# A two-layer graph network on one core: group loops written out, with constant waits and addresses

### What is the reference?

```python
h = relu(layernorm(x))
t = h @ W_node + b_node                       # layer 0
norm = (rsqrt(deg_send)[src] * rsqrt(deg_recv)[dst])[:, None]
msgs = norm * relu(t[src] + edge_attr @ W_edge + b_edge)
agg = segment_sum(msgs, dst) + relu(t + root_emb) / deg_recv[:, None]
x = x + relu(agg)
h = relu(layernorm(x))                        # layer 1
fh = h * nrm                                  # nrm = max(in_degree, 1) ** -0.5
agg = segment_sum(fh[src], dst) * nrm
o = concat([h, agg], 1) @ weight + bias
x = x + o / sqrt(sum(o * o, axis=1))
```

### What does the change do?

`rounds` now steps through all groups with a plain Python loop, so that every engine's code is written out and group numbers, wait values and addresses are constants. The old form is kept under the name `looped` for two calls that stand in a branch for inputs that break the kernel's assumptions on order.

```diff
         def rounds(eng, step, lag):
 
+            for s in range(GROUPS + lag):
+                step(s // U, s % U)
+
+        def looped(eng, step, lag):
+
             full = GROUPS // U
             for i in range(PEEL):
                 for u in range(U):
                     step(i, u)
             with eng.Fori(PEEL, full) as i:
                 for u in range(U):
                     step(i, u)
             for s in range(full * U, GROUPS + lag):
                 step(s // U, s % U)
...
-                rounds(dve, receive_step, 0)
+                looped(dve, receive_step, 0)
...
-                rounds(pe, receive_step, 0)
+                looped(pe, receive_step, 0)
```

### What does the profiler show before the change?

How to read it: one execution, slowest core, us unless ns; L and a number is a source line. 1 busy time by engine, 2 the same in 40 slices (tenths; PEclk the granted TensorE clock), 3 DMA queues, 4 the chain that set the end, 5 groups by cost and what they waited for, 6 DMA issues and landing times.

```text
span 1528.3 us, 41081 instructions
## 1 busy us (share of the span) xinstructions
PE 1283.5 (84%) x8866; PEld 1037.9 (68%) x8867; DVE 1165.6 (76%) x4329; ACT 922.4 (60%) x3289; POOL 983.4 (64%) x1278
## 2 busy tenths in 40 slices
PE   7999699994988777877768778179998998988987
PEld 4555577772766555655556556179988888888987
DVE  7777767668588777787778778448887788778887
ACT  0000477771577766676667667446776677677776
POOL 0000699996777777766667660277777777777771
PEclk9999799997999999998999999579999999999999
DMA  4000498883799888988889887415555555555553
GB/s 119 0 0 0 140 287 281 281 261 108 226 306 278 267 263 262 285 262 248 247 269 276 247 247 236 158 51 148 160 150 149 147 153 146 146 149 144 156 146 109
DMA packets 267774, 286.92 MB, mean 188 GB/s; under 512 B 27227, under 2 KB 179654, under 8 KB 267658
## 3 DMA queue, kind: packets, MB, share of 16 engines
q1 hardware_dynamic: 148490, 131.12, 29.4%
q10 hardware_dynamic: 94080, 102.99, 19.5%
q0 software_dynamic: 25088, 51.63, 14.0%
HBM read 182.66 MB, written 102.96 MB: 187 GB/s over the span
## 4 chain that ended last, share of the span: by engine, by line
PE 28%; DVE 22%; POOL 20%; issue 20%; DVEq 4%; DMA 3%; ACT 1%; ACTq 1%; SPq 0%; POOLq 0%
POOL ring L626 12%; PE bank L292 9%; POOL h L644 8%; PE bank L1048 7%; PE bank L1092 7%; DVE v L911 5%; DVE bnst L934 4%; DVE x L925 4%; DMA ring<-table,src_use 3%; DVE pick L859 2%; DVEq L852 1%; PE bank L1170 1%; DVE mv L896 1%; PE bank L1172 1%; DVE scales L892 1%
## 5 line engine op out<-in xcount | busy, mean ns | idle before, releaser
L1092 PE MATMUL bank<-ring,pick 128*128 x3344 | 443.8, 289 | 181.1 <-DVE v L911 115.2
L1092 PEld LDWEIGHTS bank<-ring,pick 128*128 128x128 f32 x3344 | 413.9, 200 | 264.5 <-issue 263.9
L626 POOL DMA_INDIRECT ring<-table,src_use x392 | 397.9, 1015 | 184.0 <-issue 174.8
L626 POOL DMA_INDIRECT gath<-table,src_use x392 | 400.7, 1022 | 165.6 <-issue 119.6
L859 DVE TENSOR_TENSOR pick<-iota,rel 128x512 f32<-128x512 f32 x418 | 270.1, 690 | 195.4 <-PE bank L1092 144.6
L644 POOL TENSOR_SCALAR h<-xb,rs,nb 128x128 f32<-128x128 f32 x392 | 173.1, 454 | 164.9 <-DVE nb L762 164.8
L1251 ACT ACTIVATE q<-ya,scales 128x128 f32<-128x128 f32 x392 | 125.4, 390 | 168.9 <-DVE scales L892 166.3
L1311 ACT ACTIVATE agg<-bank,scales 128x128 f32<-128x128 f32 x392 | 112.1, 368 | 153.4 <-PE bank L1092 152.7
L1283 ACT ACTIVATE h<-x,bi,sc 128x128 f32<-128x128 f32 x392 | 161.4, 493 | 0.6 <-ACT h L1283 0.5
L1048 PE MATMUL bank<-w,hT 128*128 128x128 f32 x784 | 155.5, 280 | 7.1 <-issue 4.9
L1048 PE MATMUL bank<-w,aT 128*128 128x128 f32 x784 | 151.6, 275 | 0.0
(11 more groups left out here) (121 smaller groups left out, 2007.6 us busy)
## 6 DMA issues: line engine op xcount, KB each, us to landing
xb<-in_x SPq DMA_DIRECT2D x196, 256.0 KB, 4.5
table<-ya ACTq DMA_DIRECT2D x98, 258.0 KB, 3.7
ya<-table SPq DMA_DIRECT2D x98, 258.0 KB, 4.0
edge<-in_edgeT SPq DMA_DIRECT2D x98, 256.0 KB
x_dram<-x ACTq DMA_DIRECT2D x98, 256.0 KB, 2.9
table<-h ACTq DMA_DIRECT2D x98, 256.0 KB
xb<-x_dram SPq DMA_DIRECT2D x98, 256.0 KB
out<-x ACTq DMA_DIRECT2D x98, 256.0 KB
```

The lines of the kernel that those rows point to most:

```text
L626: pool.indirect_dma_start(out=dst, out_offset=None, in_=table, in_offset=bass.IndirectOffsetOnAxis(ap=col, axis=0)).then_inc(landed, 16)
L1092: return mm(out[:, j * apart:j * apart + w], pick[:, par, k * T + j, :], ring_flat[:, k * w:][:, bass.ds(place[j], w)], start=k == 0 and j ...
```

### What were the times without the change?

| quantity | value |
|---|---|
| median of 3 (lowest, highest) | 1530.5 us (1528.68, 1531.53) |
| profiled execution: time, span | 1530.37 us, 1528.3 us |
| TensorE, weight load | 1283.5 us (84%), 1037.9 us (68%) |
| VectorE | 1165.6 us (76%) |
| ScalarE | 922.4 us (60%) |
| GpSimd | 983.4 us (64%) |
| mean DMA rate | 188 GB/s |
| instruction transfers | 87 packets with 0.71 MB, 29 packets with 0.48 MB |
| chain that ended last | TensorE 28%, VectorE 22%, GpSimd 20%, "issue" 20%, VectorE's sequencer 4% |

### Faster or slower?

The kernel now needs 4.8% less time.

| | before | after |
|---|---|---|
| median (lowest, highest), us | 1531.0 (1528.7, 1532.3) | 1456.2 (1454.7, 1461.7) |
| ratio, 95% interval | | 0.9519 (0.9492 to 0.9547) |
| span of the profiled execution, us | 1528.3 | 1454.5 |

What follows compares the result with a forecast made beforehand. The prediction took VectorE's chain with its loop jumps to bound layer 0, the gain capped by gathers and DMA engines. It summed 1530.5 - 38 (layer 0) - 4 (layer 1) - 1 (rest) = 1487.5 us, between 1472 and 1508.

Steps and rivals of the forecast that it cites:

- A jump costs 4.9 us, nine cost 44 us, all on the path: VectorE's loop in layer 0: each jump back at a lap's end costs about 4.9 us, nine cost 44 us, removed when written out.
- Without the 43.6 us of waits GpSimd issues back to back and layer 0 can't shrink further: Layer 0's gathers: GpSimd's 43.6 us of waits for free buffers were taken as the cap on the gain.
- The cap: Layer 0: the limit that the gathers set on the gain, GpSimd's 43.6 us of waits for free buffers.
- Values in registers, put at nothing: VectorE's step in layer 0: no saving counted beyond the jumps; the reads of `third` and `place` stay.
- Two caps, 38 us for layer 0: Layer 0: gain capped by GpSimd's 43.6 us of waits and by DMA rate; 38 us counted after more code loading.
- second cap: Layer 0's DMA engines: at 295 in place of 264 GB/s a 48.5 us lap takes 43.4 us, saving 5.1 us.
- The small terms: Outside layer 0: 4 us saved in layer 1 and 1 us in the rest, with the node transform bound by GpSimd.
- The rival, straight code that runs dry while the DMA engines are full: Written-out code stalls an engine, two 4.9 us stalls for each of nine laps: 1574 us; chance of slower 0.04.

### Why the direction was right and the size too small

**The main cause is VectorE's loop in layer 0.** With that loop alone put back into the written-out kernel, the time was 1523.5 us; with that loop alone written out in the kernel before, 1468.9 us, where the kernel before took 1532.9 beside them; the whole change gives 1456.2 from 1531.0. Within it, the jumps at the ends of laps cost about 44 us and the values held in registers (group numbers, wait values, addresses) about 21 us more: with VectorE's loop in two laps, so one jump in place of nine, and the registers kept, the kernel took 1484.3 us, which is 39.2 us less than with nine jumps, or 4.9 us a jump; of the 26.2 us that remained to the written-out form, 4.9 belong to the jump that was left. This is the split with the jumps taken out first; constants with the jumps kept were not tried.

**"A jump costs 4.9 us, nine cost 44 us, all on the path": right.** Read from two waits in the chain at the end of one lap (2.83 and 2.06 us) and a row that counts nine of them, it came out at the same 4.9 us when eight of nine jumps were taken out. The Trainium skill, "Runtime: NRT & Kernel Launch", section "Instruction fetch mechanics", says that a taken branch to code outside the current window of two pages makes the engine fetch it by DMA before it goes on. The trace agrees as far as it goes: VectorE waits for no engine there, and with VectorE's layer alone written out the code loaded fell from 1.19 to 0.95 MB. That the waits are such fetches isn't seen directly.

**"Without the 43.6 us of waits GpSimd issues back to back and layer 0 can't shrink further": the step that failed.** The prediction took GpSimd's waits for free buffers in layer 0 as the most that the layer could gain. But these waits are not all that a slow VectorE costs. The buffers let the gathers run up to eight groups ahead, so when the last gather was issued the other engines were groups behind, and the layer went on for 64.7 us; in the written-out kernel it went on for 33.9 us. How far behind can be counted: each group takes two matrix instructions that add its gathered rows, and 12 of them ran after the last gather before the change and 2 after it, so six groups and one. Layer 0 shrank by 33.6 us while gathers ran and by 30.8 us behind them. That this backlog is apart from the waits shows with VectorE in two laps of 40 groups: GpSimd waited only 9.3 us for buffers, and yet that kernel saved 26 us less than the written-out one (48.6 against 74.8 us), with 65.4 us behind the last gather. The gathers do set a floor, and the page before held it: 392 gathers at 1.02 us and a gap of 0.30 us, 518 us (522.9 measured). To this comes the work behind the last gather, 33.9 us where only one group is left. The cap alone doesn't explain the miss, since the sum had no more than the 44 us of the jumps to cap; the rest is the next step.

**Values in registers, put at nothing: the other step that failed.** The prediction counted jumps and took the rest of the step as it was, with a remark that the reads of `third` (does a group need a third matrix) stay. But with the jumps gone, constants in place of registers brought another 21 us, 0.27 us for each of the 80 groups in the loop. The trace of the kernel before carried the sign of it. VectorE's waits in its layer 0 (440 to 930 us) have these rows, from the same view as the 33.3 us at the laps' ends:

```profile
DVE pick L859 <- issue: 38.1, 39, 2.5
...
DVE pick L859 <- PE bank L1092: 28.8, 42, 0.9
```

Together they are 66.9 us in 81 waits before `pick`. Nine of these, of 2.0 to 2.5 us, are the second waits of the jumps; the others make some 48 us, 0.67 us each, against 23.6 us in 82 waits, 0.29 us each, in the written-out kernel. The 21 us are what the layer gained, and VectorE's own step lost more than that. Its steps, from one `scales` to the next, show it: six steps of the first lap, with no jump among them, took 5.64 us each (462.29 to 496.15 us), and the same six written out 5.05 us each (457.44 to 487.74 us). The waits say the same: with the loop in two laps VectorE waited 0.40 us a group longer before `pick` (0.69 against 0.29) and 0.16 us before `scales`, 0.56 us together. About half of it became time, because the written-out VectorE is faster than the gathers, which take 5.34 us a group (522.9 / 98): from 440 to 870 us it waits 13.9 us for TensorE and 9.0 us for ScalarE instead. In the loop its steps without a jump took 5.47 us on average, slower than the gathers, so the backlog could not be worked off there even between jumps. That the read of `third` at a computed address is the larger part of the registers' cost is argued from the waits before `pick`; it wasn't tried alone.

**"Two caps, 38 us for layer 0": mis-sized, it gave 64.4 us.** With VectorE's loop alone put back 65.4 us were lost again, jumps and registers together. The prediction's second cap, from the DMA rate (295 GB/s, 43.4 us for a lap of 48.5), was near: eight groups of gathers now take 42.7 us (522.9 / 98 x 8), at 300 GB/s. It saves 5.1 us a lap, 51 us over ten laps, and the prediction called that about the same as 43.6. It then went down to 38 us for the loading of more code, and that took nothing that shows: layer 0 took 557.0 us with VectorE's layer alone written out and 0.95 MB loaded, and 556.8 us with everything written out and 2.55 MB.

**The small terms were small:** 5.4 us in layer 1 (4 predicted) and 4.0 us ahead of layer 0's gathers (1 predicted). GpSimd bounds the node transform as before, and issues its gathers in layer 1 without a break.

**The rival, straight code that runs dry while the DMA engines are full, didn't happen.** The DMA engines were 95% busy in the middle of layer 0, 2.55 MB of code were loaded in place of 1.19, and from 440 to 870 us VectorE's longest wait under "issue" was 0.9 us. The first 16 groups of layer 0 had been written out in the kernel before as well, and ran there with the DMA engines 94% busy and VectorE busy 44.37 of 49 us.

### What carries over to other kernels?

Where a loop's lap ends, look for waits that name no other engine, count them, and ask whose they are: only the loop of the engine that sets the pace is worth writing out, and here one engine in one stage gave 64 of 75 us. When an engine in front runs ahead into buffers, its waits are not the whole price of the slow one: add what is still to be done when the front one has finished, and take the floor from the front engine's own work plus a short drain. In a step on the path, count the register-held values as well as the jumps: where the same step stands written out elsewhere in the trace, compare the two.

### What did the runs show of the hardware that was not expected?

- A jump back cost about 4.9 us on VectorE with the DMA engines 85 to 88% busy around it, as two waits: 3.66 and 1.76 us where the lap had 40 groups, 2.83 and 2.06 us in a lap of eight. The nine jumps of the kernel before have 4.7 to 5.7 us each, so the one jump of the longer lap (5.4 us) was no dearer.
- Writing out VectorE's layer 0, in a loop of ten laps before, lowered the code loaded from 1.19 to 0.95 MB. Writing out all other loops as well raised it to 2.55 MB, and no wait of VectorE in layer 0 shows for it.
- Values held in registers made VectorE's step of layer 0 about 0.6 us longer where no other engine held it up (5.64 against 5.05 us for the same six steps), though VectorE's busy time hardly moved with the change (1165.6 and 1163.8 us).
